# Latent attention of a fused eight-core layer: scores as 64x64-deep products in two banks, the product with v moved between two turns

**Profile.** The page is one execution under the profiler, slowest core; times in us unless marked ns, Lnnn a source line. Parts: engine busy times, 40 slices in busy tenths (PEclk is TensorE's granted clock), DMA queues, the critical chain, the costliest instruction groups (busy, mean ns, idle before and its releaser), DMA issues.

```text
span 402.7 us, 8366 instructions; the slowest of 8 cores (395.3 to 402.7 us)
## 1 busy us (share of the span) xinstructions
PE 321.2 (80%) x2735; PEld 223.3 (55%) x2735; DVE 275.6 (68%) x690; ACT 258.7 (64%) x676; POOL 200.9 (50%) x233
## 2 busy tenths in 40 slices
PE   0779988613999999157699999999999999988752
PEld 0447556401577776024366667676676767665621
DVE  2278756786497787235576867888888986866564
ACT  0468767415466665025989897979989797986232
POOL 4468865214433330257575757757566574621230
PEclk9999988555799999656999999999999999999885
DMA  4622313481122220000000000000000000000000
GB/s 128 199 61 91 98 50 99 119 251 31 44 52 53 55 44 28 26 13 14 2 15 1 15 0 10 6 3 14 2 15 7 2 9 2 7 2 3 7 7 22
DMA packets 12224, 16.16 MB, mean 40 GB/s; under 512 B 1955, under 2 KB 9254, under 8 KB 12182
## 3 DMA queue, kind: packets, MB, share of 16 engines
q1 hardware_dynamic: 9718, 12.53, 10.5%
q0 software_dynamic: 1248, 2.56, 2.8%
q10 hardware_dynamic: 1216, 0.53, 0.5%
HBM read 13.05 MB, written 2.56 MB: 39 GB/s over the span
## 4 chain that ended last, share of the span: by engine, by line
PE 48%; ACT 18%; issue 12%; DVE 10%; POOL 8%; DMA 4%; ACTq 0%; POOLq 0%; DVEq 0%
POOL perceiver_rnorm L1062 5%; PE bank L1284 4%; ACT probs L1100 4%; PE bank L843 4%; PE bank L844 4%; PE bank L845 4%; PE bank L1321 4%; ACT perceiver_q_diag L1085 3%; PE bank L871 2%; PE bank L1242 2%; ACT perceiver_squares L1111 2%; PE bank L1222 2%; DMA ctx_rows<-ctx 2%; PE bank L1210 2%; PE bank L598 2%
## 5 line engine op out<-in xcount | busy, mean ns | idle before, releaser
L1062 POOL TENSOR_TENSOR perceiver_rnorm<-perceiver_square_sums,half_pow 128x8 f32<-128x8 f32 x48 | 83.0, 1737 | 42.7 <-DVE perceiver_square_sums L1205 42.3
L1205 DVE TENSOR_REDUCE perceiver_square_sums<-perceiver_squares 128x8 f32<-128x512 f32 x48 | 31.5, 681 | 32.8 <-ACT perceiver_squares L1111 32.8
L1100 ACT ACTIVATE probs<-bank,perceiver_neg_peak 128x128 f32<-128x128 f32 x128 | 45.5, 372 | 0.4
L823 POOL DMA_INDIRECT experts_rows_blk<-z_out,row_of x23 | 22.2, 965 | 38.2 <-PE bank L853 26.3
L1321 PE MATMUL bank<-perceiver_kT,perceiver_q_diag 128*128 128x128 f32 x256 | 35.4, 281 | 4.0 <-ACT probs L1100 3.3
L1184 DVE SCALAR_TENSOR_TENSOR perceiver_qk_n<-perceiver_rnorm,bank 128x512 f32<-128x512 f32 x48 | 31.8, 680 | 8.8 <-POOL perceiver_rnorm L1062 8.8
L1111 ACT ACTIVATE perceiver_squares<-bank 128x512 f32<-128x512 f32 x48 | 27.7, 619 | 14.2 <-PE bank L1212 14.2
L1321 PEld LDWEIGHTS bank<-perceiver_kT,perceiver_q_diag 128*128 128x128 f32 x256 | 31.1, 191 | 7.2 <-issue 6.3
L1210 PE MATMUL bank<-w_h,perceiver_z_h 128*128 128x512 bf16 x80 | 31.7, 396 | 2.2 <-POOL perceiver_z_l L1056 2.2
L1211 PE MATMUL bank<-w_l,perceiver_z_h 128*128 128x512 bf16 x80 | 31.6, 395 | 0.0
L1212 PE MATMUL bank<-w_h,perceiver_z_l 128*128 128x512 bf16 x80 | 31.6, 395 | 0.0
(11 more groups left out here) (250 smaller groups left out, 886.6 us busy)
## 6 DMA issues: line engine op xcount, KB each, us to landing
attention_raw<-split_w SPq DMA_DIRECT2D x16, 480.0 KB, 3.5
sorted_y<-experts_rows_blk SPq DMA_DIRECT2D x23, 64.0 KB, 1.5
ternary_raw<-tern_w SPq DMA_DIRECT2D x1, 768.0 KB, 6.5
z_out<-z_rows SPq DMA_DIRECT2D x8, 64.0 KB, 3.2
perceiver_w_out<-perc_out SPq DMA_DIRECT2D x1, 512.0 KB
out<-xres SPq DMA_DIRECT2D x8, 64.0 KB, 1.5
experts_rows_blk<-z_out,row_of POOLq DMA_INDIRECT x23, 2.9
ctx_rows<-ctx ACTq DMA_DIRECT2D x1, 320.0 KB, 8.4
```

The source lines that it names most:

```text
L1062: pool.tensor_tensor(rnorm[:, b], square_sums[:, b], c.half_pow[:, 0:8], ALU.pow).then_inc(rnorm_done, 1)
L1100: act.activation(probs[:, b, u], ps_s[:, u * P:(u + 1) * P], ACT.Exp, bias=neg_peak[:, b, u:u + 1], accum_out=sums[:, b, u:u + 1]).then_in ...
L1205: dve.reduce_sum(square_sums[:, b], squares[:, b].rearrange("p (h d) -> p h d", d=D1), AX.X).then_inc(reduced, 1)
```

**Timings so far.**

- time, median of 3 runs: 404.0 us (402.44 to 418.91)
- profiled execution, its own time: 404.54 us
- span of its slowest core (core 6): 402.7 us
- spans of the 8 cores: 395.3 to 402.7 us
- mean granted TensorE clock of core 6: 0.898 of full speed
- busy over the span: TensorE, VectorE, ScalarE, GpSimd: 80%, 68%, 64%, 50%
- chain that ended last, by engine: TensorE 48%, ScalarE 18%, issue 12%, VectorE 10%, GpSimd 8%, DMA 4%

**Task.**

```python
def _L1_xattn_ref(x, latents, mask, ...):           # x: context (128, 64, 128), latents: (128, 64, 128)
    h, d = 16, 64
    xn, ln = layernorm(x, ...), layernorm(latents, ...)
    q = (ln @ Wq)                                    # 16 heads of 64
    kv = concatenate([xn @ Wkv, ln @ Wkv], axis=1)   # 128 keys and values per sequence
    qn = rmsnorm(q, qn_g) * d ** -0.5
    kn = rmsnorm(k, kn_g)
    sim = einsum('bhid,bhjd->bhij', qn, kn)          # 64 x 128 for each head
    sim = where(padded_mask, sim, -max)              # only the 64 context keys can be masked
    attn = softmax(sim)
    out = einsum('bhij,bhjd->bhid', attn, v)
    return out @ Wout + bout
x = x + tanh(g_xattn[1]) * _L1_xattn_ref(ctx_1024, _layernorm(x), mask, ...)
```

**Change tried.** A group becomes both sequences of a tile with 4 of the 16 heads. The scores become eight products with 64 rows of weights and 64 columns, one for each head and sequence, on plain turned queries `qT` in place of `q_diag`; heads in the lower half of the rows write to one bank and those in the upper half to a second one, and four small mask products come first in place of one at the end. Turned queries leave through one ScalarE copy in place of two. Keys and values are made in two products of 256 columns in place of one of 512, each in three terms as before. The second score bank comes from the output of probabilities and values, which now shares a bank with the values and the turned probabilities: the product that makes the values moves behind the output product, the projection and the turn of the keys, and waits for VectorE's copy of the output, which moves ahead of the normalisation of the probabilities.

```diff
@@ -931,12 +931,12 @@
     return stage
 
 
-def perceiver(m, banks, late, c, a, xres, ctx_rows, context_mv, context_rstd, context_rstd_done, w_h, w_l,
+def perceiver(m, banks, ps_s, late, c, a, xres, ctx_rows, context_mv, context_rstd, context_rstd_done, w_h, w_l,
               share, slot, slots_done, sorted_y, experts_out):
 
 
 
-    G, HALF = 4 * NT, INNER // 2
+    G, HALF, QUARTER = 4 * NT, INNER // 2, INNER // 4
     OUT_LAG = 13
     LAST_OUT = G + 9
     FETCH = 2
@@ -962,16 +962,17 @@
     square_sums = m.sb("square_sums", [P, 3, 8])
     rnorm = m.sb("rnorm", [P, 3, 8])
     qk_n = m.sb("qk_n", [P, 3, HALF])
-    kT = m.sb("kT", [P, 2, 4, P])
-
-    q_diag = m.sb("q_diag", [P, 2, 4, 2, P])
-    v = m.sb("v", [P, 4, HALF])
+    kT = m.sb("kT", [P, 2, 2, 2, P])
+
+    qT = m.sb("qT", [P, 2, 4, P])
+    v = m.sb("v", [P, 4, 2, QUARTER])
     neg_peak = m.sb("neg_peak", [P, 2, 4])
     sums = m.sb("sums", [P, 2, 4])
     rsum = m.sb("rsum", [P, 2, 4])
 
-    ps_kq, ps_s = banks[0:3], banks[3]
-    ps_vp, ps_o, ps_t = banks[5:8]
+    ps_kq, ps_t = banks[0:3], banks[7]
+    ps_vp = ps_o = banks[5]
+    scores = ps_s[:].rearrange("p (r x) -> p r x", r=2)[:, :, 0:2 * P].rearrange("p r (u n) -> p r u n", u=2)
 
     w_in, fetched = m.sem("w_in"), [m.sem(f"fetched{b}") for b in range(FETCH)]
     (context_normed, ready, added, norm_steps, rstd_done, z_done, z_turned, zT_done,
@@ -984,7 +985,7 @@
         "rnorm_done", "kq_normed", "v_made", "v_copied", "k_turned", "q_turned",
         "kT_copied", "q_copied", "scores_done", "peaks_done", "probs_done", "rsum_done",
         "probs_normed", "probs_turned", "probsT_copied", "o_made", "o_copied", "y_made", "x_done"))
-    LOADED, READY = 16 * 4, 3
+    LOADED, READY = 16 * 4, 2
 
     def context_of(q):
 
@@ -1031,7 +1032,6 @@
                           ALU.subtract, ALU.mult).then_inc(context_normed, 1)
 
     def gpsimd_start(pool):
-        pool.memset(q_diag[:], 0.0).then_inc(ready, 1)
         pool.wait_ge(slots_done, 1)
         pool.wait_ge(experts_out, 16 * NB)
         fetch(pool, 0)
@@ -1067,7 +1067,7 @@
         act.wait_ge(k_turned, g + 1)
         if g >= 2:
             act.wait_ge(scores_done, g - 1)
-        act.copy(kT[:, g % 2].rearrange("p u n -> p (u n)"), ps_t[:]).then_inc(kT_copied, 1)
+        act.copy(kT[:, g % 2].rearrange("p b u n -> p (b u n)"), ps_t[:]).then_inc(kT_copied, 1)
 
     def scalar(act, s):
         if s == 0:
@@ -1080,11 +1080,8 @@
                 act.wait_ge(q_turned, pair + 1)
                 if pair >= 2:
                     act.wait_ge(scores_done, 2 * (pair - 1))
-                for h in range(2):
-                    r = slice(h * S, (h + 1) * S)
-                    act.activation(q_diag[r, hb, :, :, h * S:(h + 1) * S],
-                                   ps_t[r, :].rearrange("p (u q n) -> p u q n", u=4, q=2),
-                                   ACT.Identity, scale=qk_gain[r, :]).then_inc(q_copied, 1)
+                act.activation(qT[:, hb].rearrange("p u n -> p (u n)"), ps_t[:], ACT.Identity,
+                               scale=qk_gain[:]).then_inc(q_copied, 1)
             else:
                 copy_keys(act, g)
         if live(s, 7, G):
@@ -1092,12 +1089,12 @@
             act.wait_ge(v_made, g + 1)
             if g >= 4:
                 act.wait_ge(o_made, g - 3)
-            act.copy(v[:, g % 4], ps_vp[:]).then_inc(v_copied, 1)
+            act.copy(v[:, g % 4].rearrange("p b n -> p (b n)"), ps_vp[:]).then_inc(v_copied, 1)
             act.wait_ge(peaks_done, g + 1)
             if g >= 2:
                 act.wait_ge(probs_normed, g - 1)
             for u in range(4):
-                act.activation(probs[:, b, u], ps_s[:, u * P:(u + 1) * P], ACT.Exp,
+                act.activation(probs[:, b, u], scores[:, u // 2, u % 2, :], ACT.Exp,
                                bias=neg_peak[:, b, u:u + 1],
                                accum_out=sums[:, b, u:u + 1]).then_inc(probs_done, 1)
         if live(s, 5, G) and (s - 5) % 2 == 0:
@@ -1133,8 +1130,16 @@
         if live(s, 7, G):
             g, b = s - 7, (s - 7) % 2
             dve.wait_ge(scores_done, g + 1)
-            dve.tensor_reduce(neg_peak[:, b], ps_s[:].rearrange("p (u n) -> p u n", u=4), AX.X,
+            dve.tensor_reduce(neg_peak[:, b].rearrange("p (r u) -> p r u", r=2), scores, AX.X,
                               ALU.max, negate=True).then_inc(peaks_done, 1)
+        if live(s, 9, G):
+            g = s - 9
+            t, quarter = g // 4, g % 4
+            dve.wait_ge(o_made, g + 1)
+            if g % 4 == 0 and t >= 2:
+                dve.wait_ge(y_made, t - 1)
+            dve.tensor_copy(oT[:, t % 2, 2 * quarter:2 * quarter + 2].rearrange("p u b n -> p (u b n)"),
+                            ps_o[:, 0:4 * S]).then_inc(o_copied, 1)
         if live(s, 8, G):
             g, b = s - 8, s % 2
             dve.wait_ge(probs_done, 4 * (g + 1))
@@ -1163,14 +1168,6 @@
                                          xres[:, t, :], ALU.mult, ALU.add).then_inc(added, 1)
                 dve.wait_ge(added, TOP * t + n + 1)
             dve.bn_stats(stats[:, b, :], xres[:, t, :]).then_inc(norm_steps, 1)
-        if live(s, 9, G):
-            g = s - 9
-            t, half, q = g // 4, (g // 2) % 2, g % 2
-            dve.wait_ge(o_made, g + 1)
-            if g % 4 == 0 and t >= 2:
-                dve.wait_ge(y_made, t - 1)
-            dve.tensor_copy(oT[:, t % 2, 4 * half:4 * half + 4, q, :],
-                            ps_o[:, 0:4 * S].rearrange("p (u n) -> p u n", u=4)).then_inc(o_copied, 1)
         if live(s, 4, G):
             g = s - 4
             for keys, n in products(g):
@@ -1214,7 +1211,7 @@
     def turn_keys(pe, g):
 
         if g % 2 == 0:
-            pe.wait_ge(q_copied, 2 * (g // 2 + 1))
+            pe.wait_ge(q_copied, g // 2 + 1)
         else:
             pe.wait_ge(kT_copied, g)
         pe.wait_ge(kq_normed, products(g)[-1][1] + 1)
@@ -1243,26 +1240,16 @@
                 mm.then_inc(q_turned, 1)
             else:
                 turn_keys(pe, g)
-        if live(s, 7, G):
-            g = s - 7
-            t, half, q = g // 4, (g // 2) % 2, g % 2
-            first = W_KV + INNER + half * HALF
-            if g >= 2:
-                pe.wait_ge(probsT_copied, g - 1)
-            elif g >= 1:
-                pe.wait_ge(v_copied, g)
-            three(pe, ps_vp[:], keys_of(z_h, t, q), keys_of(z_l, t, q), slice(first, first + HALF)).then_inc(v_made, 1)
         if live(s, 9, G):
 
             g, b = s - 9, (s - 9) % 2
             pe.wait_ge(probsT_copied, g + 1)
-            if g >= 1:
-                pe.wait_ge(o_copied, g)
-            for u in range(4):
-                for h in range(2):
-                    mm = pe.matmul(ps_o[h * D1:(h + 1) * D1, u * S:(u + 1) * S],
-                                   v[:, g % 4, u * P + h * D1:u * P + (h + 1) * D1],
-                                   probsT[:, b, u, h * S:(h + 1) * S], start=True, stop=True)
+            for u in range(2):
+                for q in range(2):
+                    for r in range(2):
+                        mm = pe.matmul(ps_o[r * D1:(r + 1) * D1, (2 * u + q) * S:(2 * u + q + 1) * S],
+                                       v[:, g % 4, q, u * P + r * D1:u * P + (r + 1) * D1],
+                                       probsT[:, b, 2 * r + u, q * S:(q + 1) * S], start=True, stop=True)
             mm.then_inc(o_made, 1)
         if live(s, 2, G) and (s - 2) % 4 == 0:
             t, b = (s - 2) // 4, ((s - 2) // 4) % 2
@@ -1286,20 +1273,38 @@
             pe.matmul(ps_t[:, 0:P], c.ones_row[:], b_out[:], start=False, stop=True).then_inc(y_made, 1)
         if live(s, 5, G) and (s - 5) % 2 == 0:
             turn_keys(pe, s - 5)
+        if live(s, 7, G):
+            g = s - 7
+            t, quarter = g // 4, g % 4
+            first = W_KV + INNER + quarter * QUARTER
+            if g >= 2:
+                pe.wait_ge(o_copied, g - 1)
+            elif g >= 1:
+                pe.wait_ge(v_copied, g)
+            for q in range(2):
+                mm = three(pe, ps_vp[:, q * QUARTER:(q + 1) * QUARTER], keys_of(z_h, t, q), keys_of(z_l, t, q),
+                           slice(first, first + QUARTER))
+            mm.then_inc(v_made, 1)
 
     def tensor_rest(pe, s):
         if live(s, 3, G):
             g = s - 3
-            t, half, q = g // 4, (g // 2) % 2, g % 2
+            t, half, quarter = g // 4, (g // 2) % 2, g % 4
             if g % 4 == 0:
                 pe.wait_ge(z_l_done, t + 1)
             for keys, n in products(g):
-                b = n % 3
+                out = ps_kq[n % 3]
                 if n >= 3:
                     pe.wait_ge(kq_normed, n - 2)
-                first = (W_KV if keys else W_Q) + half * HALF
-                x_h, x_l = (keys_of(v, t, q) if keys else latents_of(v, t) for v in (z_h, z_l))
-                three(pe, ps_kq[b][:], x_h, x_l, slice(first, first + HALF)).then_inc(kq_made, 1)
```

(41 more changed lines are left out.)

**Estimate beforehand.** It took the ring of scores, peak, exponentials and next scores to bound the changed kernel: 3.1 us longer in each of eight tiles, 25 us, some lost at the ends, +22 us, so 426 us, 8 times in 10 between 406 and 440.

**After the run.** Slower: a run takes 7.6% more time than it did.

The changed kernel took 433.7 us (median of 4 runs, 431.78 to 435.69) beside 403.6 us for the kernel before: ratio 1.0763, 95% interval 1.0721 to 1.0806. Some executions of any of these kernels take some per cent longer, with the cores of one die at a lower granted clock; ratios and intervals leave them out. The profiled execution took 431.8 us and has spans of 417.9 to 430.1 us; the slowest core is core 4 with a mean granted clock of 0.886.

What follows compares the result with a forecast made beforehand.

Steps and rivals of the forecast that it cites:

- TensorE looks like the limit: From 240 to 280 us TensorE is busy about 97% at full granted clock, so its instruction stream looks like the limit.
- a ring (scores, peak, exponentials, next scores): In each of 32 groups the next scores overwrite what the exponentials read; values copy's start to next scores took 2.1 us.
- the other outcome that was named: Queue absorbs the later exponentials, TensorE stays the limit, 16 us saved with 4 us of waits: 388 us; faster given 0.14.
- the 4 us of waits named with it: Waits set beside the 16 us saved in the outcome where TensorE stays the limit, ending at 388 us.
- Smaller scores: Score products on quarters of the array, 0.6 us for 1.13: saves 0.5 us in each group, 16 us in all.
- The wait of the key turn for the copy of q: TensorE's 5.4 us wait before the key turn, most of which the single copy of q was to end.
- Waits around the shared bank: Step without q: waits for the probabilities' copy before the output product and VectorE behind it, about 1 us together.
- the stall of 1 us in front of the scores: Step without q: only 1.25 us of TensorE work covers the 2.1 us from copy to next scores; stalls about 1 us.
- The step with the projection: The final projection, 2.2 us, now stands ahead of the values and gives no cover: about 1.5 us longer.
- The steps that turn q: The two steps of each tile with q were to come out even or 0.2 us longer.
- The discount of 3 us for the ends: Of 25 us over eight tiles, some is lost again at the ends, leaving +22 us.

**Why the slowdown was forecast rightly, and where its terms were off.**

The change made the kernel 30 us slower, 403.6 to 433.7 us (ratio 1.0763, 1.0721 to 1.0806). The forecast was 426 us, from 406 to 440. One round of engine work on a group is called a step; a tile has four, two that turn q, one with the final projection and one with neither. Late tiles are those from about 280 us on, where the next block already runs between the steps.

**The main cause.** The values product moved behind the output product, the projection and the turn of the keys, while ScalarE kept copying the values ahead of the exponentials. So the exponentials wait for the values product, and the next scores, which go to the same bank, wait for the exponentials. In the changed kernel TensorE waited 19.0 us in all for exponentials ahead of the scores, 3.3 us before. With the one copy put behind the exponentials, and all else of the change in place, the kernel took 407.3 us and that wait was 0.3 us: 26.4 of the 30.1 us hang on that order. The kernel before with nothing but the values product moved, without the small scores and the shared bank, took 444.7 us.

**TensorE looks like the limit, but a ring (scores, peak, exponentials, next scores) sets the step: right.** From 240 to 280 us TensorE's busy time fell from 38.94 to 33.00 us of 40 at full granted clock while the steps became longer. So the other outcome that was named, 388 us with TensorE still the limit, did not come. (That figure is 404 less 16 us; the 4 us of waits named with it are not in it.) Work was not added to the busiest engine; the work that hid the ring was taken from behind the values product.

**Smaller scores, 0.5 us in each group, save 16 us: near in the sum, but seen only while the ring sets the step.** The product block took 0.67 us for 1.13 us. From the kernel with the values product moved and the bank shared (448.9 us) to the changed one, what was added saved 15.2 us. By step of a late tile it was 0.82 and 0.85 us where q is turned, 0.42 us in the step with neither, and 0.02 us in the one with the projection, where the wait for ScalarE's copy of the keys ahead of the projection grew from 0.99 to 1.17 us. With the copy of the values behind the exponentials, where the ring no longer sets the step, the small scores and the single copy of q bring nothing to be seen: 407.3 us beside 403.6, and 4.78 us for 4.67 in the step with neither q nor projection. What takes their gain there was not isolated. The wait of the key turn for the copy of q, which was to end almost wholly, went only from 5.4 to 3.7 us: the copy is half as long, but the values product no longer stands between the turn of q and the turn of the keys to cover it. Against the same order with two copies it went from 9.5 to 1.8 us (200 to 360 us).

The Trainium skill, "TensorEngine Tiling (Array Packing)", section Key Properties, says that different tiles can load weights and multiply in parallel. The trace agrees: 16 instructions of 128 columns each go by in 0.67 us, one every 42 ns, where 8 full-size ones, also of 128 columns, took 1.13 us, one every 141 ns.

The Trainium skill, "TensorEngine Tiling (Array Packing)", section "Gotcha 1: PSUM Pressure", says that different row tiles write to different PSUM banks. The changed kernel follows this: its scores take a second bank, for which the output of probabilities and values gave up its own. No run here put both halves in one bank.

**Waits around the shared bank cost about 1 us in the step with neither q nor projection: too much.** With the move in place, sharing the bank left that step as it was in late tiles (6.15 against 6.14 us) and made such steps 0.2 to 0.65 us longer in early ones. The step was forecast at about 6.4 us, from 4.85 before in an early tile; it came to 6.12 in early tiles and to 5.73 (from 4.67) in late ones. In an early one TensorE waited 0.36 us for the copy of the probabilities and 0.23 us for VectorE, 0.59 us for the 1 us of the forecast, and the stall of 1 us in front of the scores was 0.78 us. The whole kernel took 448.9 us with the shared bank and 444.7 us without it, but with intervals that overlap a little.

**The step with the projection becomes 1.5 us longer: right in early tiles, too little in late ones.** In an early tile it became 1.58 us longer (6.79 to 8.37), in late ones 1.89 (7.18 to 9.07). The wait of the projection for the copy of the keys grew with it, from 1.0 to 4.0 us between 200 and 360 us, and the sum left that out. With the values product ahead of the projection the step took 7.29 us and the kernel 424.1 us, so nearly all of the 1.89 us is the late product.

**The steps that turn q come out even or 0.2 us longer: this part missed.** In late tiles they became 0.50 and 0.38 us longer. In the first one, which is as much longer in early tiles, the ring is the cause: with the values copied behind the exponentials it took 5.93 us, before 6.07. The second is only 0.1 to 0.2 us longer in early tiles, as forecast. In late ones the ring isn't the cause: the step stayed at 6.34 us with the values copied behind the exponentials, and TensorE waits 0.53 us in it for VectorE's `ternary_hid`, which the next block turns. In the changed kernel VectorE starts that work 3.47 us after the scores begin, in the kernel before 2.74 us after them:

```profile
336.12 0.42 DVE L1141 COPY oT<-bank 128x256 f32<-128x256 f32 x1 [0.33 <-PE bank L1250]
...
337.27 0.74 DVE L1565 SCALAR_TENSOR_TENSOR ternary_hid<-bank,ternary_back,ternary_swish 128x512 f32<-128x512 f32 x1
...
338.07 0.40 PE L1546 MATMUL bank<-ident_b,ternary_hq 128*128 128x128 bf16 x4 [0.53 <-DVE ternary_hid L1565]
```

The copy of the output now stands ahead of it and waits 0.33 us itself for the output product; with its own 0.42 us that is about the 0.73 us by which the work starts later. The forecast never costed this move. No run put the copy back, so this is read from the trace and not shown by a run.

**The sum.** Forecast was 3.1 us a tile, 25 us in eight tiles, less 3 at the ends. A late tile became 3.83 us longer (23.88 to 27.71): the terms of the projection's step and of the two steps with q, 0.4 and 0.5 to 0.9 us a tile too small, outweigh the 0.5 us by which the remaining step was put too high. Early tiles became only 3.2 to 3.6 us longer, so the forecast of a tile was near there, partly because its errors offset each other. From the first scores to the last, 31 steps, core 1 took 179.1 us before and 206.4 us after: 27.3 us, or 3.5 us a tile, and the two profiled executions are 27.2 us apart (404.5 and 431.8). Some of that is clock: in the last of these steps (380 to 391 us) the granted clock was 0.84, in the kernel before 1.00 to the last scores. The discount of 3 us for the ends was hardly to be seen.

**What to carry to other kernels.**

In a software pipeline in which every engine runs its stream in order, look for the ring that goes through a buffer held once, here scores, peak, exponentials, next scores, and ask what stands in each engine's queue inside it. A copy ahead of the exponentials costs little as long as its input comes early (in the kernel before it waited 3.9 us in all, in the changed one 62.9); move the product that feeds it back and the ring grows by the whole way. Before a product is moved, list what stood behind it and hid its followers; and where the move is forced by a bank, the order on the consumer's queue has to move with it: here two pieces swapped on ScalarE were worth 26 us of 434. And the time by which a product is shorter is not yet a saving: with the ring out of the way, scores that take 0.4 us less in each group left the kernel 3.7 us above the one before, as other waits had come with them.

**What the runs showed of the hardware that was not expected.**

Eight 64x64 score products of 128 columns in fp32 (16 instructions) took 0.67 us on the four quarters of the array, when full-size products doing the same on half-zero weights took 1.13 us in 8 instructions: twice the instructions in 0.6 of the time. Instructions on different quarters overlap: one started every 42 ns, where a full-size one of as many columns took 141 ns.

TensorE's granted clock fell for some 3 us in the middle of the block on some cores and not on others. On core 4 of the changed kernel the turn of q at 290.84 took 1.09 us for the usual 0.60, and the output product behind it 1.12 us for 0.69, as at the lower of the two levels (1.2 and 2.4 GHz); the granted clock of 290 to 310 us was 0.91. Before it fell TensorE had been busy 16.2 of 20 us. The same tile took 28.99 us there and 27.70 us on core 1, which had been busy 16.7 of the same 20 us and kept the full clock. Cores 2, 3 and 7 show such a fall between 230 and 270 us (0.91 in a stretch of 20 us), cores 0, 1, 5 and 6 none from 230 to 350 us. The kernel before, busy 18.3 to 19.7 of every 20 us from 210 to 350 us, kept the full clock there on all cores. So did the kernel before with the values product moved, which was busy only 15.4 to 16.8 of 20 us. What makes the difference stays open.
